# A recommendation tower on one core: four-sample interaction, a chain divided over quarter steps, scaling on POOL, float32 projection

## The chip, the core and the metric

The kernel runs on one core of a Trainium2 chip. The metric is the device time of one execution in microseconds. TensorE is called PE, VectorE DVE, ScalarE ACT, GpSimd POOL, and SyncE SP; SP issues the plain DMAs, POOL the indirect ones (gathers).

## The reference

For each of 2048 samples, 26 embedding rows of 64 floats are gathered from 26 tables. Each row is projected to 128 features and normalised, the 26 rows are mixed to 32, normalised again over the 32, and joined by the normalised dense vector; the pairwise products of these 33 vectors go through a linear layer, a layer norm and three more layers.

```python
x = layer_norm(dense_t @ Wd.T, gd, bd)
y = layer_norm(jnp.einsum('bnd,ed->bne', sparse_t, Ws), gs, bs)
y = jnp.einsum('bne,pn->bep', y, Wsi)
y = layer_norm(y, gsi, bsi)
T = jnp.concatenate([x[:, None, :], jnp.swapaxes(y, 1, 2)], axis=1)
Z = jnp.einsum('bnd,bmd->bnm', T, T)
out = layer_norm(Z[:, TRIL_I, TRIL_J] @ Wl.T, gl, bl)   # the first 384 columns are used
h = jnp.concatenate([out, r_dense_t], axis=1)
h = jnp.maximum(h @ W_top1 + b_top1, 0.0)
h = jnp.maximum(h @ W_top2 + b_top2, 0.0)
y = h @ W_top3
```

## The kernel before, in words

There are 16 tiles of 128 samples. A tile's rows are 13 chunks of 128 rows, each chunk twice 64 floats wide (one half for each 64 samples of the tile), in two buffers `rows` that alternate. A tile is worked in four quarters (chunks 0 to 3, 4 to 6, 7 to 9, 10 to 12). Each engine has a program written out by hand, a list of steps per quarter w (lines 464 to 492 for DVE, 711 to 744 for PE, 886 to 925 for ACT), and semaphores order them; an engine runs its own list strictly in order.

POOL (lines 529 to 553): per chunk it adds the tables' first rows to the ids of both halves (L545, 128x2 integers), waits for that sum on a semaphore (L547), counts (L548), and issues two gathers (L549) of 128 rows of 64 floats. So there are 208 additions and 416 gathers. From tile 2 on a tile's gathers wait until the tile before last is scaled.

A quarter then runs so: PE transposes its chunks (`turn`, L617), ACT copies them out (L801), PE multiplies them by a 128x128 gram matrix (L623), DVE multiplies by the rows and sums (L382, L391), which gives each row's variance without the projection; ACT takes the root (L809), DVE the reciprocal (L400) and scales the rows (`scale_rows`, L407). PE mixes the scaled rows of all samples of the quarter (`mix`, L634). The mixed sums are split into a high and a low part, as float32r: ACT keeps the high part (L818), DVE the low one (L417), for each half of 64 partitions in turn, so that both parts stand over 128 partitions. PE projects them with two weights, `proj_hi` and `proj_lo` (L643, L644), DVE adds a bias (L425), ACT squares (L787), DVE sums (L435), ACT roots (L793), DVE takes the reciprocal (L442) and scales into `r_vec` (L450). PE multiplies each sample's 34 vectors by themselves (`interact`, L657): 32 samples in a quarter, each by one product of 32 columns of weights and 35 moving columns, four samples beside each other on the array. ACT copies the result into `zs` (L825). A float32 product is two passes in the trace, a transpose or a float32r product one.

All this happens in quarter w, but for what follows the square (L435 to L657, L825), which is done in quarter w + 1. When a tile's four quarters are in `zs`, SP moves it to DRAM (L514) and back, transposed, into `zd` (seven moves, L520). PE runs the linear layer (L670, ten passes of 512 columns), ACT and DVE the norm (L845 to L856, L462), PE the transposes (L677), the first layer (L690, 40 passes of 128 columns, of which 16 take the dense inputs), the second (L701, 16) and the third (L708, 4); these are placed in the quarters of the following two tiles.

Before the first quarter there is preparation: weights are centred, and the dense vectors are projected and normalised for all samples (lines 277 to 351, 559 to 586, 749 to 761). The first `turn` waits for its end. Lines 598, 591 and 607 (sums of x, folded biases) run in quarters 0 to 4.

Of the kernel before, what the change touches and what calls it, by code (L numbers as in the profile page):

```python
# [24 lines left out]
P = 128  # L25
# [33 lines left out]
STAGES = QUARTERS + 2 * BANKS  # L59
ZQUADS = SPB * 2 // QUAD  # L60
Z_MOVES = len(PLACES) * 16
Z_OUT = 1 * 16
# [24 lines left out]
def block_rows(k):  # L87
    return PLACES[k][0], PROJ - PLACES[k][1]

# [8 lines left out]
def tower(nc, io):  # L98
    with ExitStack() as ctx:
# [21 lines left out]
        proj_hi = sb("proj_hi", [P, E], F32R)  # L121
        proj_lo = sb("proj_lo", [P, E], F32R)
# [27 lines left out]
        ids = [sb(f"ids{i}", [P, 2 * CHUNKS], I32) for i in range(2)]  # L150
# [7 lines left out]
        mixed = sb("mixed", [P, 2, 2, BANK], F32R)  # L158
# [5 lines left out]
        r_vec = sb("r_vec", [P, QUADS, QUAD, ITEMS])  # L164
        zs = sb("zs", [P, BLOCKS, QUADS, STEPS])
# [20 lines left out]
        ids_seen = sem("ids_seen")  # L186
# [19 lines left out]
        mix_hi = sem("mix_hi")  # L206
        mix_lo = sem("mix_lo")
# [37 lines left out]
        def over_tiles(eng, body):  # L245

            body(0, 0, True, True, False, False)  # L250
            body(1, 1, True, True, True, False)
            body(2, 0, True, True, True, True)
            body(3, 1, True, True, True, True)
            with eng.Fori(2, TILES // 2 - 1) as i:
                body(i * 2, 0, True, True, True, True)
                body(i * 2 + 1, 1, True, True, True, True)
            body(TILES - 2, 0, True, True, True, True)
            body(TILES - 1, 1, False, True, True, True)
            body(TILES, 0, False, False, True, True)
            body(TILES + 1, 1, False, False, False, True)  # L260


        @block.vector
        def _(dve):
# [21 lines left out]
            step(v.tensor_tensor(gs_row[:], ws_t[:], gs_row[:], ALU.mult))  # L286
            step(v.tensor_copy(proj_hi[:], gs_row[:]))
            step(v.tensor_tensor(proj_lo[:], gs_row[:], proj_hi[:].bitcast(F32), ALU.subtract))
# [27 lines left out]
            step(v.memset(r_vec[:, :, :, ONE:X], 1.0))  # L316
            step(v.memset(r_vec[:, :, :, PAD:ITEMS], 0.0))
# [58 lines left out]
            def square_form(k):  # L376
                t, q = divmod(k, BANKS)
                dve.wait_ge(gram_done, k + 1)
                if t:
                    dve.wait_ge(mix_done, min(k - 2, BANKS * t))  # L380
                a, b = GROUPS[q][0], GROUPS[q][-1] + 1
                v.tensor_tensor(scaled[:, a:b, :], bank_g[:, 0:(b - a) * P].rearrange("p (c n) -> p c n", n=P),  # L382
                                rows[t % 2][:, a:b, :], ALU.mult).then_inc(quad_done, 1)

            def row_mean_square(k):
# [5 lines left out]
                v.tensor_reduce(row_var[:, 2 * a:2 * b], scaled[:, a:b, :].rearrange("p c (a d) -> p (c a) d", d=D),  # L391
                                AX_X, ALU.add).then_inc(var_done, 1)

            def row_reciprocal(k):
                t, q = divmod(k, BANKS)
                dve.wait_ge(row_std_done, k + 1)
                if t:
                    dve.wait_ge(rows_scaled, k - 3)
                a, b = GROUPS[q][0], GROUPS[q][-1] + 1
                v.reciprocal(row_r[:, 2 * a:2 * b], row_std[:, 2 * a:2 * b]).then_inc(rstd_done, 1)  # L400

            def scale_rows(k):
                t, q = divmod(k, BANKS)
                dve.wait_ge(rstd_done, k + 1)
                dve.wait_ge(var_done, k + 1)
                a, b = GROUPS[q][0], GROUPS[q][-1] + 1
                v.tensor_tensor(scaled[:, a:b, :].rearrange("p c (a d) -> p (c a) d", d=D),  # L407
                                rows[t % 2][:, a:b, :].rearrange("p c (a d) -> p (c a) d", d=D),
                                row_r[:, 2 * a:2 * b].rearrange("p (n o) -> p n o", o=1)
                                .broadcast_to([P, 2 * (b - a), D]), ALU.mult).then_inc(rows_scaled, 1)  # L410

            def keep_low(k, blk):
# [607 lines left out]
```

## Time and profile before

| | |
|---|---|
| median of 3 runs | 757.07 us (755.62 to 759.71) |
| the profiled execution | 757.49 us |
| its span, first to last instruction | 755.7 us |
| mean granted clock of TensorE | 0.928 of full speed |

The profile is one execution. An engine is busy while an instruction of it runs; waiting, register instructions and the issue of moves aren't counted. The chain of work that ended last goes back from the last instruction to what released each step. "issue" in it is time in which an engine waited for nothing that the profile shows; POOLq and SPq are the instruction queues of POOL and SP. The idle time in brackets in a timeline is that just before the instruction, with what ended it. Ends of PE's instructions are modelled.

### The profile page before, as it was taken

How to read it: one execution, taken by the hardware profiler on the slowest of the kernel's cores; microseconds unless marked ns; L12 is line 12 of the kernel's file. 1: busy time of each engine (PE TensorE's matmuls, PEld its weight loads, DVE VectorE, ACT ScalarE, POOL GpSimd, SP SyncE). 2: the span in 40 equal slices, each digit the busy share in tenths (PEclk: the TensorE clock that was granted, in tenths of full speed). 3: DMA queues.
4: the chain of work that ended last, by engine and by line, in shares of the span. 5: the costliest groups of instructions: out<-in, count | busy, mean ns of one | idle time of the engine just before them, and what ended most of it. 6: DMA issues, size and time to landing. Idle time of an engine off the chain costs nothing.

```text
span 755.7 us, 18142 instructions
## 1 busy us (share of the span) xinstructions
PE 571.0 (76%) x6783; PEld 439.8 (58%) x6783; DVE 501.6 (66%) x837; ACT 333.6 (44%) x791; POOL 462.1 (61%) x628
## 2 busy tenths in 40 slices
PE   3676767777878787878778786778778787777866
PEld 3544645656665665756565655657565566656544
DVE  3756677777777777777766675766776676766720
ACT  0325444444545545444544453544443543544422
POOL 5666666666666666666666666666666666666300
PEclk9666879999999999999989998989999998999999
DMA  8311121212121211112121211212121211212010
GB/s 298 121 21 21 20 68 20 69 21 68 20 69 20 69 23 51 38 20 70 21 69 22 67 20 20 70 22 68 20 69 20 56 35 20 70 21 68 12 50 0
DMA packets 27203, 36.43 MB, mean 48 GB/s; under 512 B 8918, under 2 KB 17776, under 8 KB 26608
## 3 DMA queue, kind: packets, MB, share of 16 engines
q0 software_dynamic: 13312, 13.66, 10.3%
q1 hardware_dynamic: 13808, 21.65, 8.4%
q8 instruction: 54, 0.88, 0.5%
q14 instruction: 29, 0.23, 0.1%
HBM read 26.09 MB, written 9.18 MB: 47 GB/s over the span
## 4 chain that ended last, share of the span: by engine, by line
POOL 49%; issue 43%; PE 3%; DMA 2%; POOLq 1%; DVE 1%; ACT 1%; SPq 0%; DVEq 0%
POOL rows L549 42%; POOL ids L545 7%; PE bank_z L670 1%; DMA zx<-zs 1%; PE bank_d L690 1%; POOLq L547 1%; POOLq L548 0%; DMA rows<-in_table,ids 0%; DMA row_base<-in_row_base 0%; PE bank_z L708 0%; PE bank_z L701 0%; SPq L520 0%; DMA zd<-zx 0%; PE bank_a L634 0%; DVE y_var L435 0%
## 5 line engine op out<-in xcount | busy, mean ns | idle before, releaser
L549 POOL DMA_INDIRECT rows<-in_table,ids x416 | 410.6, 987 | 237.6 <-POOL ids L545 165.9
L417 DVE TENSOR_TENSOR mixed<-bank_a,mixed 64x512 fp32r<-64x512 f32 x128 | 88.2, 689 | 91.5 <-ACT mixed L818 87.0
L818 ACT CAST mixed<-bank_a 64x512 fp32r<-64x512 f32 x128 | 74.3, 581 | 133.9 <-PE bank_a L634 132.3
L634 PE MATMUL bank_a<-wsi_b,scaled 128*128 128x192 f32 (+3 forms) x512 | 91.9, 325 | 46.4 <-DVE scaled L407 46.3
L634 PEld LDWEIGHTS bank_a<-wsi_b,scaled 128*128 128x128 f32 x512 | 79.7, 198 | 77.4 <-DVE scaled L407 76.6
L623 PE MATMUL bank_z<-gram,rows_t 128*128 128x128 f32 x416 | 71.9, 319 | 50.5 <-ACT rows_t L801 50.3
L435 DVE TENSOR_REDUCE y_var<-y_sq 128x32 f32<-128x1024 f32 x64 | 78.1, 1220 | 44.5 <-ACT y_sq L787 44.5
L787 ACT ACTIVATE y_sq<-y 128x512 f32<-128x512 f32 x128 | 80.6, 630 | 60.6 <-DVE y L425 54.3
L623 PEld LDWEIGHTS bank_z<-gram,rows_t 128*128 128x128 f32 x416 | 59.9, 219 | 64.3 <-ACT rows_t L801 64.3
L450 DVE TENSOR_TENSOR r_vec<-y,y_r 128x512 f32<-128x512 f32 x128 | 88.1, 689 | 2.2
L670 PE MATMUL bank_z<-wl,zd 128*128 128x512 f32 x160 | 78.6, 622 | 3.7 <-DMA zd<-zx 3.7
L382 DVE TENSOR_TENSOR scaled<-bank_z,rows 128x512 f32<-128x512 f32 (+1 forms) x64 | 37.8, 591 | 46.1 <-PE bank_z L623 42.7
L643 PE MATMUL bank_b<-mixed,proj_hi 128*128 128x512 f32 x64 | 33.4, 522 | 37.4 <-DVE mixed L417 37.4
L690 PE MATMUL bank_d<-z_t,w 128*128 128x128 f32 x384 | 59.6, 297 | 2.2 <-ACT z_t L862 2.2
L809 ACT ACTIVATE row_std<-row_var,eps 128x8 f32<-128x8 f32 (+1 forms) x64 | 19.2, 300 | 92.1 <-DVE row_var L391 92.1
L657 PE MATMUL bank_z<-r_vec 128*32 128x35 f32 x4096 | 58.2, 203 | 0.9 <-DVE r_vec L450 0.5
L690 PEld LDWEIGHTS bank_d<-z_t,w 128*128 128x128 f32 x384 | 54.4, 213 | 2.7 <-issue 2.6
L545 POOL TENSOR_TENSOR ids<-ids_all,row_base 128x2 int32<-128x2 int32 x208 | 51.3, 246 | 7.6 <-DMA row_base<-in_row_base 3.2
L670 PEld LDWEIGHTS bank_z<-wl,zd 128*128 128x128 f32 x160 | 45.3, 302 | 17.4 <-DMA zd<-zx 3.9
L657 PEld LDWEIGHTS bank_z<-r_vec 128*32 128x32 f32 x4096 | 48.1, 112 | 11.8 <-issue 4.8
L617 PE MATMUL bank_z<-ident,rows 128*128 128x128 f32 x208 | 37.6, 298 | 21.2 <-DMA rows<-in_table,ids 19.0
L425 DVE TENSOR_TENSOR y<-bank_b,y_bias 128x512 f32<-128x512 f32 x64 | 44.3, 692 | 8.5 <-PE bank_b L644 2.6
(106 smaller groups left out, 747.7 us busy)
## 6 DMA issues: line engine op xcount, KB each, us to landing
zx<-zs SPq DMA_DIRECT2D x16, 560.0 KB, 3.2
rows<-in_table,ids POOLq DMA_INDIRECT x416
dense_t<-in_dense_t SPq DMA_DIRECT2D x1, 2048.0 KB, 8.5
wl<-in_wl SPq DMA_DIRECT2D x1, 1280.0 KB, 13.3
w<-in_w SPq DMA_DIRECT2D x1, 1280.0 KB, 16.1
zd<-zx SPq DMA_DIRECT2D x16, 80.0 KB
wsi_b<-in_wsi_b SPq DMA_DIRECT2D x1, 1248.0 KB, 11.4
zd<-zx SPq DMA_DIRECT2D x16, 70.0 KB
```

The costliest lines, as they stand in the source:

```text
L417: v.tensor_tensor(mixed[other, k % 2, blk, :], bank_m[own, :], mixed[own, k % 2, blk, :].bitcast(F32), ALU.subtract).then_inc(mix_lo, 1)
L435: v.tensor_reduce(y_var[:, k % BANKS, :], y_sq[:, k % 2, :, :].rearrange("e a (s p) -> e (a s) p", p=PROJ), AX_X, ALU.add).then_inc(y_var_ ...
L450: ins = v.tensor_tensor(r_vec[:, quad:quad + SPB // QUAD, :, Y0:PAD], y[:, k % 2, blk, :].rearrange("e (g s p) -> e g s p", g=SPB // QUAD, ...
L545: nc.gpsimd.tensor_tensor(ids[par][:, n:n + 2], ids_all[:, bass.ds(t * (2 * CHUNKS) + n, 2)], row_base[:, n:n + 2], ALU.add).then_inc(ids_ ...
L549: nc.gpsimd.indirect_dma_start(rows[par][:, c, D * blk:D * (blk + 1)], None, io["table"], bass.IndirectOffsetOnAxis(ap=ids[par][:, n:n + 1 ...
L623: mm = pe.matmul(bank_g[:, n * P:(n + 1) * P], rows_t[:, c, :], gram[:], start=True, stop=True)
L634: mm = pe.matmul(bank_m[:, o:o + num * PROJ], scaled[:, c, :], wsi_b[:, w0:w0 + num, :], start=(n == 0), stop=(n == len(wins) - 1), skip_g ...
L657: mm = pe.matmul(bank_i[PROJ * s:PROJ * (s + 1), n * ITEMS:(n + 1) * ITEMS], own[:, Y0:PAD], own, start=True, stop=True)
L670: mm = pe.matmul(bank_l, zd[:, :, s], wl[:, s, :], start=(s == 0), stop=(s == STEPS - 1))
L690: mm = pe.matmul(bank_d[:, k * TILE:(k + 1) * TILE], w1[:, c, k * P:(k + 1) * P], z_t[:, c, :] if c < 3 else dense[c - 3], start=(c == 0), ...
L787: nc.scalar.activation(y_sq[:, k % 2, blk, :], y[:, k % 2, blk, :], ACT.Square).then_inc(y_squared, 1)
L818: nc.scalar.copy(mixed[own, k % 2, blk, :], bank_m[own, :]).then_inc(mix_hi, 1)
```

## The change

- POOL adds the tables' first rows to all ids in one instruction ahead of the gathers. DVE's `scale_rows` goes; POOL scales, one half chunk (128x64) ahead of each gather, 18 half chunks behind it. There is no loop any more, all 416 steps are written out.
- The variance's products go into a buffer `quad` of their own, where they stood in `scaled` before.
- The chain of a quarter is divided: mixing and projection are done 3 quarter steps after the turn, bias, square and sum 4, root's reciprocal, scaling and interaction 5; the linear layer's first steps 11 steps after a tile's first quarter, and so on. The dense part of the first layer is issued ahead of the rest.
- The mixed sums are kept by one float32 copy of 128x512 on ACT; there is no low part on DVE. The projection is one float32 product over 64 rows for each half.
- The interaction takes four samples in one product: `r_vec` has the four samples innermost, the weights are 128 columns, the moving side 140, and the result holds all pairs of the four samples. Eight such products in a quarter, in batches of 3, 3 and 2 that share one bank, with a copy by ACT after each (420, 420 and 280 columns). `zs` keeps all pairs, and SP picks a sample's own ones by four moves in place of one.

```diff
-STAGES = QUARTERS + 2 * BANKS
-ZQUADS = SPB * 2 // QUAD
+STAGES = QUARTERS + 4 * BANKS
+LAG_M, LAG_Y, LAG_R = 3, 4, 5
+LINEAR, DENSE = 11, 12
+ROWS_PER_LANE = TILES * 2 * CHUNKS
+SCALE_LAG = CHUNKS + 5
+ZBATCH = [3, 3, 2]
+ZCOLS = QUAD * ITEMS
 Z_MOVES = len(PLACES) * 16
-Z_OUT = 1 * 16
+Z_OUT = QUAD * 16
...
+def tile_of(w, first):
+    return (w - first) // BANKS
+
+
+def due(w, first):
+    return (w - first) % BANKS == 0 and 0 <= tile_of(w, first) < TILES
...
+        quad = sb("quad", [P, 4, 2 * D])
...
-        mixed = sb("mixed", [P, 2, 2, BANK], F32R)
+        mixed = sb("mixed", [P, 2, BANK])
...
-        r_vec = sb("r_vec", [P, QUADS, QUAD, ITEMS])
-        zs = sb("zs", [P, BLOCKS, QUADS, STEPS])
+        r_vec = sb("r_vec", [P, QUADS, ITEMS, QUAD])
+        zs = sb("zs", [P, QUAD, BLOCKS, QUADS, STEPS])
...
-            def scale_rows(k):
...
-            def keep_low(k, blk):
...
-                    r_vec[:, quad:quad + SPB // QUAD, :, Y0:PAD],
+                    r_vec[:, quad:quad + SPB // QUAD, Y0:PAD, :].rearrange("e g p s -> e g s p"),
...
+                if LAG_R <= w < QUARTERS + LAG_R:
+                    y_reciprocal(w - LAG_R)
+                    y_scale(w - LAG_R, 0)
+                    y_scale(w - LAG_R, 1)
+                if LAG_Y <= w < QUARTERS + LAG_Y:
+                    keep_y(w - LAG_Y, 0)
+                    keep_y(w - LAG_Y, 1)
...
-                sp.dma_start(zx.rearrange("j p k g i -> (j p) k g i"), zs[:]).then_inc(z_out, 16)
+                for j in range(QUAD):
+                    sp.dma_start(zx[j], zs[j:P:QUAD, j, :, :, :]).then_inc(z_out, 16)
...
+            def scale_half(m):
+                t, n = divmod(m, 2 * CHUNKS)
+                c, blk = divmod(n, 2)
+                q = group_of(c)
+                if n == 2 * GROUPS[q][0]:
+                    pool.wait_ge(rstd_done, BANKS * t + q + 1)
+                    if t:
+                        pool.wait_ge(mix_done, min(BANKS * (t - 1) + q + 2, BANKS * t))
+                half = slice(D * blk, D * (blk + 1))
+                nc.gpsimd.tensor_tensor(scaled[:, c, half], rows[t % 2][:, c, half],
+                                        row_r[:, n:n + 1].broadcast_to([P, D]), ALU.mult).then_inc(rows_scaled, 1)
...
+            for m in range(ROWS_PER_LANE + SCALE_LAG):
+                if m >= SCALE_LAG:
+                    scale_half(m - SCALE_LAG)
...
-                    if blk == 0:
-                        nc.gpsimd.tensor_tensor(ids[par][:, n:n + 2], ids_all[:, bass.ds(t * (2 * CHUNKS) + n, 2)],
-                                                row_base[:, n:n + 2], ALU.add).then_inc(ids_ready, 1)
-                        pool.wait_ge(ids_ready, t * CHUNKS + c + 1)
-                        pool.sem_inc(ids_seen, 1)
...
+                        pool.wait_ge(rows_scaled, m - 2 * (2 * CHUNKS) + 1)
                     nc.gpsimd.indirect_dma_start(
-                        rows[par][:, c, D * blk:D * (blk + 1)], None, io["table"],
-                        bass.IndirectOffsetOnAxis(ap=ids[par][:, n:n + 1], axis=0)).then_inc(gathered[par][group_of(c)], 16)
-
-            over_tiles(pool, gather)
+                        rows[t % 2][:, c, D * blk:D * (blk + 1)], None, io["table"],
+                        bass.IndirectOffsetOnAxis(ap=ids_all[:, m:m + 1], axis=0)).then_inc(gathered[t % 2][q], 16)
...
-                    pe.matmul(bank_y[blk][:], proj_hi[:], mixed[:, k % 2, blk, :], start=True, stop=False)
-                    pe.matmul(bank_y[blk][:], proj_lo[:], mixed[:, k % 2, blk, :], start=False, stop=True)\
+                    half = slice(D * blk, D * (blk + 1))
+                    pe.matmul(bank_y[blk][:], gs_row[half, :], mixed[half, k % 2, :], start=True, stop=True)\
...
-                for n in range(ZQUADS):
-                    for s in range(QUAD):
-                        own = r_vec[:, ZQUADS * q + n, s, :]
-                        mm = pe.matmul(bank_i[PROJ * s:PROJ * (s + 1), n * ITEMS:(n + 1) * ITEMS],
-                                       own[:, Y0:PAD], own, start=True, stop=True)
+                if k or batch:
+                    pe.wait_ge(zs_kept, len(ZBATCH) * k + batch)
+                if batch == 0:
+                    pe.wait_ge(r_ready, k + 1)
+                first = q * (2 * SPB // QUAD) + sum(ZBATCH[:batch])
+                for n in range(ZBATCH[batch]):
+                    four = r_vec[:, first + n, :, :].rearrange("e i s -> e (i s)")
+                    mm = pe.matmul(bank_i[:, n * ZCOLS:(n + 1) * ZCOLS], four[:, Y0 * QUAD:PAD * QUAD], four,
+                                   start=True, stop=True)
...
+                if w < QUARTERS:
                     turn(w)
-                if top and q == 0:
-                    turn_z(tile - 2)
-                if top and q == 2:
-                    second_layer(tile - 2)
-                if top and q == 3:
-                    third_layer(tile - 2)
-                if new:
+                if LAG_M <= w < QUARTERS + LAG_M:
+                    mix(w - LAG_M)
+                if w < QUARTERS:
                     gram_product(w)
+                if LAG_R <= w < QUARTERS + LAG_R:
+                    interact(w - LAG_R, 0)
                 if w < 4:
                     add_up_x(w)
                 if w == 1:
                     fold()
                 if w == 4:
                     fold_bl()
-                if top and q == 0:
-                    first_layer(tile - 2, range(0, 2))
-                if top and q == 1:
-                    first_layer(tile - 2, range(2, 4))
-                if 1 <= tile <= TILES and q == 2:
-                    linear(tile - 1, range(0, 2))
-                if 1 <= tile <= TILES and q == 3:
-                    linear(tile - 1, range(2, STEPS))
-                if new:
-                    mix(w)
-                if old:
-                    interact(w - 1)
-                if new:
-                    project(w)
+                if due(w, LINEAR + 2):
+                    turn_z(tile_of(w, LINEAR + 2))
+                if due(w, LINEAR + 3):
+                    first_layer(tile_of(w, LINEAR + 3))
+                if due(w, LINEAR + 5):
+                    second_layer(tile_of(w, LINEAR + 5))
+                if due(w, LINEAR + 6):
+                    third_layer(tile_of(w, LINEAR + 6))
+                if due(w, LINEAR) and tile_of(w, LINEAR) < TILES - 1:
+                    linear(tile_of(w, LINEAR), range(0, 3))
+                if due(w, LINEAR + 1):
+                    linear(tile_of(w, LINEAR + 1), range(3 if tile_of(w, LINEAR + 1) < TILES - 1 else 0, STEPS))
+                if LAG_R <= w < QUARTERS + LAG_R:
+                    interact(w - LAG_R, 1)
+                if LAG_M <= w < QUARTERS + LAG_M:
+                    project(w - LAG_M)
+                if LAG_R <= w < QUARTERS + LAG_R:
+                    interact(w - LAG_R, 2)
+                if due(w, DENSE):
+                    first_dense(tile_of(w, DENSE))
...
-                own = slice(D * blk, D * (blk + 1))
-                nc.scalar.copy(mixed[own, k % 2, blk, :], bank_m[own, :]).then_inc(mix_hi, 1)
-
-            def keep_z(k):
+                    act.wait_ge(y_done, 2 * (k - 1))
+                nc.scalar.copy(mixed[:, k % 2, :], bank_m[:]).then_inc(mix_kept, 1)
...
+                first, n = q * (2 * SPB // QUAD) + sum(ZBATCH[:batch]), ZBATCH[batch]
+                nc.scalar.copy(zs[:, :, :, first:first + n, :],
+                               bank_i[:, 0:n * ZCOLS].rearrange("p (g k i j) -> p j k g i", g=n, j=QUAD, k=BLOCKS))\
...
```

## Rows read from the trace of the kernel before

**Rows 1.** The page: span; busy time of each engine; chain by engine.
```profile
span 755.7 us, 18142 instructions
...
PE 571.0 (76%) x6783; PEld 439.8 (58%) x6783; DVE 501.6 (66%) x837; ACT 333.6 (44%) x791; POOL 462.1 (61%) x628
...
POOL 49%; issue 43%; PE 3%; DMA 2%; POOLq 1%; DVE 1%; ACT 1%; SPq 0%; DVEq 0%
```

**Rows 2.** Timeline of POOL: start us, us, engine, line, operation [idle before, releaser].
```profile
4.76 1.09 POOL L549 DMA_INDIRECT rows<-in_table,ids  x1 [0.95 <-POOL ids L545]
...
307.47 0.96 POOL L549 DMA_INDIRECT rows<-in_table,ids  x1 [0.81 <-POOL ids L545]
308.74 0.94 POOL L549 DMA_INDIRECT rows<-in_table,ids  x1 [0.30 <-issue]
309.70 0.20 POOL L545 TENSOR_TENSOR ids<-ids_all,row_base 128x2 int32<-128x2 int32 x1
310.71 0.96 POOL L549 DMA_INDIRECT rows<-in_table,ids  x1 [0.81 <-POOL ids L545]
...
706.53 0.95 POOL L549 DMA_INDIRECT rows<-in_table,ids  x1 [0.30 <-issue]
```

**Rows 3.** Chain that ended last, stretch 304 to 312 us: start us, us, what.
```profile
307.84 0.03 POOLq L547
...
309.94 0.02 POOLq L548
309.95 0.76 issue
```

**Rows 4.** Timeline of POOL, its first instructions.
```profile
0.25 0.10 POOL L1012 MEMSET const-float32-0.0<- 128x1 f32 x1 [0.25 <-issue]
0.28 0.10 POOL L1012 MEMSET const-float32-1.0<- 128x1 f32 x1
```

**Rows 5.** Timeline, 19 to 23 us, of DVE and POOL.
```profile
19.82 2.76 DVE L314 TENSOR_TENSOR wsi_b<-wsi_b,means 128x2496 f32<-128x2496 f32 x1
...
20.10 2.52 POOL L545 TENSOR_TENSOR ids<-ids_all,row_base 128x2 int32<-128x2 int32 x1
```

**Rows 6.** Groups by line and shape, DVE: busy us, mean ns | idle before.
```profile
L450 DVE TENSOR_TENSOR r_vec<-y,y_r 128x512 f32<-128x512 f32 x128 | 88.1, 689 | 2.2
...
L407 DVE TENSOR_TENSOR scaled<-rows,row_r 128x512 f32<-128x512 f32 x16 | 11.1, 692 | 0.5
...
L366 DVE TENSOR_TENSOR b<-bank_z,cols 128x4 f32<-128x4 f32 x1 | 0.2, 154 | 0.0
```

**Rows 7.** Timeline of the first quarter, PE and DVE.
```profile
33.39 1.12 PE L617 MATMUL bank_z<-ident,rows 128*128 128x128 f32 x4 [2.22 <-DVE x_t L334]
...
39.20 0.20 DVE L400 RECIPROCAL row_r<-row_std 128x8 f32<-128x8 f32 x1 [0.37 <-ACT row_std L809]
```

**Rows 8.** Timeline of PE, 311 to 319 us.
```profile
311.01 1.95 PE L701 MATMUL bank_z<-h,w 128*128 128x128 f32 x16
...
312.80 0.83 PE L623 MATMUL bank_z<-gram,rows_t 128*128 128x128 f32 x6
...
313.47 1.99 PE L670 MATMUL bank_z<-wl,zd 128*128 128x512 f32 x4
...
316.55 1.36 PE L634 MATMUL bank_a<-wsi_b,scaled 128*128 128x96 f32 x8 [1.09 <-DVE scaled L407]
...
317.84 1.02 PE L657 MATMUL bank_z<-r_vec 128*32 128x35 f32 x64
```

**Rows 9.** Timeline of the last tile, PE and SP's queue.
```profile
709.86 0.55 PE L617 MATMUL bank_z<-ident,rows 128*128 128x128 f32 x3 [0.81 <-DMA rows<-in_table,ids]
...
724.00 0.76 PE L657 MATMUL bank_z<-r_vec 128*32 128x35 f32 x64 [0.55 <-DVE r_vec L450]
...
725.22 0.34 SPq L514 DMA_DIRECT2D zx<-zs  x1
...
730.34 2.58 SPq L520 DMA_DIRECT2D zd<-zx  x7
```

More of the change, by code:

```diff
@@ L243, in tower @@
         block = ctx.enter_context(nc.Block())
[L245 to L260, printed above, removed]
         @block.vector
@@ L886, in _ @@
             for w in range(STAGES):
-                tile, q = divmod(w, BANKS)
-                new, old = w < QUARTERS, 1 <= w <= QUARTERS
-                top = 2 <= tile <= TILES + 1
-                if old:
-                    square(w - 1, 0)
-                    square(w - 1, 1)
-                if new:
-                    keep_turned(w)
-                if top and q == 0:
-                    keep_turned_z(tile - 2)
-                if old:
-                    y_root(w - 1)
-                if new:
+                if LAG_R < w <= QUARTERS + LAG_R:
+                    keep_z(w - LAG_R - 1, 2)
+                if due(w, LAG_R + BANKS) and w < QUARTERS + LAG_R:
+                    place_x(tile_of(w, LAG_R + BANKS) + 1)
+                if w < QUARTERS:
+                    keep_turned(w)
+                if LAG_M <= w < QUARTERS + LAG_M:
+                    keep_mixed(w - LAG_M)
+                if LAG_Y <= w < QUARTERS + LAG_Y:
+                    square(w - LAG_Y, 0)
+                if LAG_Y <= w < QUARTERS + LAG_Y:
+                    square(w - LAG_Y, 1)
+                if due(w, LINEAR + 4):
+                    relu_1(tile_of(w, LINEAR + 4))
+                if due(w, LINEAR + 6):
+                    relu_2(tile_of(w, LINEAR + 6))
+                if due(w, LINEAR + 7):
+                    keep_out(tile_of(w, LINEAR + 7))
+                if LAG_R <= w < QUARTERS + LAG_R:
+                    keep_z(w - LAG_R, 0)
+                if w < QUARTERS:
                     row_root(w)
+                if due(w, LINEAR + 2):
+                    scale_z(tile_of(w, LINEAR + 2))
                 if w < 4:
@@ L906, in _ @@
                     centre_linear()
-                if 1 <= tile <= TILES and q == 1:
-                    place_sum_x(tile - 1)
-                if 1 <= tile <= TILES and q == 3:
-                    linear_root(tile - 1)
-                if top and q == 2:
-                    relu_2(tile - 2)
-                if top and q == 3:
-                    keep_out(tile - 2)
-                if new:
-                    keep_high(w, 0)
-                    keep_high(w, 1)
-                if 1 <= tile <= TILES and q == 3:
-                    scale_z(tile - 1)
-                if old:
-                    keep_z(w - 1)
-                if new and q == 0:
-                    place_x(tile)
-                if top and q == 1:
-                    relu_1(tile - 2)
+                if w == 0:
+                    place_x(0)
+                if LAG_R <= w < QUARTERS + LAG_R:
+                    keep_z(w - LAG_R, 1)
+                if LAG_Y <= w < QUARTERS + LAG_Y:
+                    y_root(w - LAG_Y)
+                if due(w, LINEAR - 1):
+                    place_sum_x(tile_of(w, LINEAR - 1))
+                if due(w, LINEAR + 1):
+                    linear_root(tile_of(w, LINEAR + 1))
+                if due(w, LINEAR + 2):
+                    keep_turned_z(tile_of(w, LINEAR + 2))
 def column(a, n=1):
```

153 lines of the change are left out of this document (57 added, 96 removed).

## The prediction, made before the changed kernel was run

> **What bounds the kernel now.** I read the chain that ended last first: POOL holds 49% of it and "issue", gaps in which POOL waits for nothing the profile shows, 43% [rows 1]. No other engine reaches 4%, although PE is busy 76% of the span, more than POOL (61%) [rows 1]. Busy share is not the bound here; the pace of the gathers is. The timeline of POOL shows that pace: the first gather starts at 4.76 us, the last (there are 416) at 706.53 [rows 2], so (706.53 - 4.76) / 415 = 1.691 us from one to the next. An undisturbed pair takes 310.71 - 307.47 = 3.24 us [rows 2], 1.62 each; the remaining 0.07 is disturbance. A pair consists of 1.27 from gather to gather, 0.96 from gather to the id addition, and 1.01 from that to the next gather, because the gather must wait for its ids. After the last gather the kernel needs another 49.2 us.
>
> **The sum for the changed kernel** has three terms: when POOL can pass its first scaling, 397 POOL iterations (one scaling, one gather) up to the last gather, and the drain.
>
> First term. The 208 id additions become one of 128x416 ahead of the first gather. It costs between 0.20 us (the 128x2 addition [rows 2]) and 0.69 (DVE at 128x512 [rows 6]) and is covered: 18 gathers at 1.27 are done by 4.8 + 0.7 + 23 = 28 us, and then POOL's program has the first scaling, which waits for the first quarter's reciprocal. That instruction ends at 39.40 [rows 7], after a chain that the change doesn't touch (first turn at 33.39). Behind this wait all later gathers are queued, and POOL loses some 11 us, which it can afford only if it is faster afterwards. The 19th gather starts at about 39.4 + 0.5 = 39.9.
>
> Later scalings wait for reciprocals too, but ten or more iterations after their rows were issued: 15 us, against 3.3 from issue to the turn that it releases (706.53 to 709.86 [rows 2, 9]) and 6.0 from turn to reciprocal [rows 7]. I cost those waits at nothing; if PE falls behind by over 6 us, they cost what it is behind. The waits for old scalings and for the previous mixing have long been satisfied.
>
> Second term, one iteration. From gather to the instruction behind it: 0.96 [rows 2]. The scaling is 128x64 on POOL, which no row shows. The ends are 0.20 for two elements [rows 2] and 0.69, DVE with eight such halves at once [rows 6]. On DVE, 4 elements take 0.154 and 512 take 0.692, 1.06 ns per element; POOL's small addition takes 1.3 times DVE's. 0.20 + 62 x 1.06 x 1.3 ns = 0.29. I take that, as 64 elements lie nearer to two than to 512. By the Trainium skill, GPSIMD Engine Reference, section 3.1, a two-input elementwise instruction there needs about 2.6 cycles of 1.2 GHz per element, and section 4.1 advises against such work on this engine. No run here shows it; by it the scaling would take an estimated 0.33, and the total below would be 747.
>
> Then the gap between scaling and gather. A gather that follows a gather starts 0.30 after its end, with nothing to wait for; an addition that follows a gather starts 0.02 after it [rows 2]. Those are my ends. The 0.76 behind the present id addition [rows 3] is more, but there the queue holds the gather until the ids are ready; here the queue is free: it ran an instruction at 307.84, 0.37 into a gather [rows 3], so the next gather can be prepared while scaling runs. What remains is the gather's own start, 0.30, less what of the scaling's recorded time is only its completion: the first two memsets start 0.03 apart although each takes 0.10 [rows 4], so 0.07. I take 0.23.
>
> Disturbance: an id addition that began during a DVE instruction with two operands in SBUF lasted 2.52 us instead of 0.20, and ended 0.04 after it [rows 5]. Per quarter DVE now issues one such L407 and two L450 of up to 0.69 [rows 6]; the change takes L407 away and leaves two of three, so 0.07 becomes 0.05. Its ends are 0 and 0.07.
>
> Iteration: 0.96 + 0.29 + 0.23 + 0.05 = 1.53 us; 397 of them 607.4.
>
> Third term, the drain. Work on PE now lies three (mixing, projection) and five quarters (interaction) behind the turn, so when the last turn starts, PE must still run four mixings, four projections and six interactions in order before the last sample is interacted. Prices per pass: 0.122 at 128 columns (1.95 / 16), 0.50 at 512 (1.99 / 4); mixing 1.36 per quarter [rows 8]. The new interaction is 8 products of 140 columns, two passes each as the gram has: 16 x 0.122 x 140/128 = 2.13, instead of about 1.0 for 64 small passes [rows 8]. The projection is 4 passes at 0.50 = 2.0. So 4 x 1.36 + 6 x 2.13 + 4 x 2.0 + one turn and gram 1.1 + the top work due in those stages (two linears of 5.0, two second layers of 1.95, 16 dense and 24 other passes of the first layer 4.9, the rest 0.9) = 47.0 us. Now it is 724.76 - 709.86 = 14.9 [rows 9]. Behind it come 755.7 - 724.76 = 30.9 as before, less 1.95 for dense passes issued ahead, plus 3 x 0.34 for the three further moves on SP's queue [rows 9]. Drain: 3.3 + 47.0 + 30.0 = 80.3, 31 more than now.
>
> Span = 39.9 + 607.4 + 80.3 = 727.6. The profiled execution took 757.49 for a span of 755.7, so 1.8 is added: **729 us**, 3.7% less; the median of the runs, 757.07, is only 0.4 below that execution. Equal time comes at (755.7 - 120.2) / 397 = 1.60 us per iteration.
>
> **What costs or gives nothing by this sum.** DVE loses scaling and the low halves, and ACT one of two copies; both have room (66% and 44% [rows 1]) and don't set the pace, so the relief is worth nothing as long as POOL sets it. ACT's larger copies of the interaction lie in the same room. zs has one buffer, and the next tile's first copy waits until four moves are out; one needs 5.1 us (725.22 to 730.34 [rows 9]). It is hidden by PE's dense passes, turn, mixing, gram and first three products (about 5.3); uncovered it would cost some 1 us per tile, 13 in all.
>
> **The rivals.**
> *Scaling costs POOL more than the ids did* (slower). Place: each of 397 iterations. If POOL needs twice DVE's time per element (0.20 + 62 x 2.1 ns = 0.33), the gather shows its full 0.30, and disturbance stays at 0.07, an iteration is 1.66 and the time 39.9 + 659 + 80.3 + 1.8 = 781. It decides from 1.60 on, because only then is the drain not repaid. For it: gather after gather shows 0.30 with the queue free. Against: it needs all three terms near their high ends. Beyond 1.66 (scaling at 0.69) I see little, 1 in 20.
> *PE becomes the bound* (faster still). Per quarter: turn 0.40, gram 0.79, mixing 1.36, interaction 2.13, projection 2.0, and a quarter of a tile's top work (12.7) 3.2: 9.9 us, where POOL at 1.53 needs 6.5 x 1.53 = 9.9. If the gather starts 0.02 behind the scaling, POOL waits for PE: 39.4 + 64 x 9.86 + 30.9 - 12.7 (the last tile's top work, counted twice) + 1.8 = 690. It decides below 1.43 per iteration.
> *The saving is eaten exactly*: at 1.59 to 1.61 the faster pace just pays for 11 us at the start and 31 at the end: 757.
>
> **How the numbers follow.** A measurement of this kernel can tell about 0.5%, 3.8 us, from no change. POOL-paced near 1.53 (1.47 to 1.59, 705 to 753): 0.34. PE bound, 688 to 705: 0.24. Both are faster: 0.58. Same: 0.11. Slower: 0.31, mostly 761 to 788. The range 688 to 788 leaves out the far end of the scaling and a PE better than its rows; the likeliest case alone has 705 to 753.
>
> **What would show it.** Right: scalings of about 0.29, gathers 1.5 us apart, no release of a scaling by DVE after the first tile, first scaling near 39.4, the last gather near 647, 80 us behind it. Wrong: gathers over 1.6 apart; POOL idle with DVE's reciprocal as releaser in every quarter (then PE or its partners set the pace); interaction passes well off 0.13; a drain near 50, which would mean that PE was not filled by its lag.

## The result, and the profile after

The changed kernel takes 747.71 us (median of 9 runs, 746.22 to 749.17) against 756.83 of the kernel before: a ratio of 0.988 [0.986, 0.990]. So it is faster, by 1.2% where 3.7% were forecast. The profiled execution took 747.82 us for a span of 745.8.

The page after: span, engines, the chain of work that ended last, and the groups of POOL's two instructions and of DVE's scaling into `r_vec`.

```profile
span 745.8 us, 11519 instructions
...
PE 623.1 (84%) x3711; PEld 504.1 (68%) x3711; DVE 406.9 (55%) x643; ACT 337.3 (45%) x855; POOL 584.6 (78%) x837
...
POOL 70%; issue 12%; PE 11%; ACT 3%; DVE 2%; DMA 1%; SPq 0%; POOLq 0%; DVEq 0%; ACTq 0%
...
L525 POOL DMA_INDIRECT rows<-in_table,ids_all x416 | 442.5, 1064 | 68.3 <-POOL scaled L506 53.8
...
L506 POOL TENSOR_TENSOR scaled<-rows,row_r 128x64 f32<-128x64 f32 x416 | 140.9, 340 | 20.7 <-DVE row_r L389 13.2
L421 DVE TENSOR_TENSOR r_vec<-y,y_r 128x512 f32<-128x512 f32 x128 | 133.1, 1123 | 2.3
```

POOL still sets the pace, but now by work: it holds 70% of the chain, and "issue" has gone from 43% to 12% [rows 1]. PE is busier than POOL and holds 11%. The line to look at is the last: one scaling into `r_vec` takes 1.12 us on average, where it took 0.69 [rows 6], with the same number of elements.

POOL's timeline after: the first scaling, three undisturbed iterations, a disturbed one, and the last gather. The DVE line among them is the pair of scalings that ran during the disturbed gather.

```profile
38.90 0.29 POOL L506 TENSOR_TENSOR scaled<-rows,row_r 128x64 f32<-128x64 f32 x1 [9.52 <-DVE row_r L389]
39.34 0.98 POOL L525 DMA_INDIRECT rows<-in_table,ids_all  x1 [0.15 <-issue]
...
401.55 0.99 POOL L525 DMA_INDIRECT rows<-in_table,ids_all  x1 [0.16 <-POOL scaled L506]
402.55 0.31 POOL L506 TENSOR_TENSOR scaled<-rows,row_r 128x64 f32<-128x64 f32 x1
403.02 0.99 POOL L525 DMA_INDIRECT rows<-in_table,ids_all  x1 [0.16 <-POOL scaled L506]
404.02 0.31 POOL L506 TENSOR_TENSOR scaled<-rows,row_r 128x64 f32<-128x64 f32 x1
404.40 2.04 DVE L421 TENSOR_TENSOR r_vec<-y,y_r 128x512 f32<-128x512 f32 x2
404.49 1.73 POOL L525 DMA_INDIRECT rows<-in_table,ids_all  x1 [0.16 <-POOL scaled L506]
406.24 0.30 POOL L506 TENSOR_TENSOR scaled<-rows,row_r 128x64 f32<-128x64 f32 x1
...
666.01 0.98 POOL L525 DMA_INDIRECT rows<-in_table,ids_all  x1 [0.16 <-POOL scaled L506]
```

An undisturbed iteration, 401.55 to 403.02, takes 1.47: gather and step to the scaling 1.00, scaling 0.31, gap 0.16. The gather at 404.49 falls into DVE's pair and lasts 1.73 in place of 0.98. From the 19th gather to the last an iteration takes (666.01 - 39.34) / 397 = 1.579, so 0.11 of it is disturbance (what an iteration lasts beyond 1.467, the undisturbed mean), 44 us in all. Counted over POOL's timeline, 84 of the 397 iterations last over 1.6 us, mostly about 2.0; the 115 that overlap with the scaling into `r_vec` hold all of the 44 us, the other 282 none. About two thirds of it lie in gathers, a third in POOL's own scalings.

### The profile page after: what moved, and what is told of

The parts are those of the page before. It is cut to its first block, busy times and chain, and to the rows that moved or that the text cites. A ratio compares the mean times of both kernels' runs of the same rounds, so it can differ in the third digit from the quotient of the medians.

```text
span 745.8 us, 11519 instructions
## 1 busy us (share of the span) xinstructions
PE 623.1 (84%) x3711; PEld 504.1 (68%) x3711; DVE 406.9 (55%) x643; ACT 337.3 (45%) x855; POOL 584.6 (78%) x837
## 3 DMA queue, kind: packets, MB, share of 16 engines
q0 software_dynamic: 13312, 13.66, 10.3%
## 4 chain that ended last, share of the span: by engine, by line
POOL 70%; issue 12%; PE 11%; ACT 3%; DVE 2%; DMA 1%; SPq 0%; POOLq 0%; DVEq 0%; ACTq 0%
POOL rows L525 53%; POOL scaled L506 17%; PE bank_z L632 2%; PE bank_z L645 2%; PE bank_d L670 2%; PE bank_z L680 1%; DMA dense_t<-in_dense_t 1%; DVE r_vec L421 1%; PE bank_d L662 1%; PE bank_a L608 1%; PE bank_b L618 1%; PE bank_z L548 1%; PE bank_z L597 0%; DVE x_t L323 0%; ACT y_sq L735 0%
## 5 line engine op out<-in xcount | busy, mean ns | idle before, releaser
L525 POOL DMA_INDIRECT rows<-in_table,ids_all x416 | 442.5, 1064 | 68.3 <-POOL scaled L506 53.8
L632 PEld LDWEIGHTS bank_z<-r_vec 128*128 128x128 f32 x1024 | 148.2, 204 | 81.5 <-ACT zs L804 51.4
L804 ACT COPY zs<-bank_z 128x420 f32<-128x420 f32 (+1 forms) x192 | 92.2, 480 | 210.8 <-PE bank_z L632 203.7
L632 PE MATMUL bank_z<-r_vec 128*128 128x140 f32 x1024 | 175.1, 307 | 12.0 <-ACT zs L804 7.2
L506 POOL TENSOR_TENSOR scaled<-rows,row_r 128x64 f32<-128x64 f32 x416 | 140.9, 340 | 20.7 <-DVE row_r L389 13.2
L421 DVE TENSOR_TENSOR r_vec<-y,y_r 128x512 f32<-128x512 f32 x128 | 133.1, 1123 | 2.3
L371 DVE TENSOR_TENSOR quad<-bank_z,rows 128x512 f32<-128x512 f32 (+1 forms) x64 | 37.8, 590 | 105.7 <-PE bank_z L597 105.6
L618 PE MATMUL bank_b<-mixed,gs_row 64*128 64x512 f32 x128 | 79.9, 707 | 0.0
L618 PE MATMUL bank_c<-mixed,gs_row 64*128 64x512 f32 x128 | 79.8, 707 | 0.0
L796 ACT COPY mixed<-bank_a 128x512 f32<-128x512 f32 x64 | 37.5, 586 | 50.7 <-PE bank_a L608 50.7
```

The source lines that it names most:

```text
L421: ins = v.tensor_tensor(r_vec[:, quad:quad + SPB // QUAD, Y0:PAD, :].rearrange("e g p s -> e g s p"), y[:, k % 2, blk, :].rearrange("e (g ...
L506: nc.gpsimd.tensor_tensor(scaled[:, c, half], rows[t % 2][:, c, half], row_r[:, n:n + 1].broadcast_to([P, D]), ALU.mult).then_inc(rows_sca ...
L525: nc.gpsimd.indirect_dma_start(rows[t % 2][:, c, D * blk:D * (blk + 1)], None, io["table"], bass.IndirectOffsetOnAxis(ap=ids_all[:, m:m + ...
L618: pe.matmul(bank_y[blk][:], gs_row[half, :], mixed[half, k % 2, :], start=True, stop=True)\
L632: mm = pe.matmul(bank_i[:, n * ZCOLS:(n + 1) * ZCOLS], four[:, Y0 * QUAD:PAD * QUAD], four, start=True, stop=True)
L804: nc.scalar.copy(zs[:, :, :, first:first + n, :], bank_i[:, 0:n * ZCOLS].rearrange("p (g k i j) -> p j k g i", g=n, j=QUAD, k=BLOCKS))\
```

## The experiments

Two questions: why POOL loses 44 us and not 20, and what each part of the change is worth. All nine runs in one table; "iteration" is the mean from the 19th gather to the last of the profiled execution, "drain" the span behind the last gather's start.

| kernel | time, us | ratio to before | last gather | iteration | drain |
|---|---|---|---|---|---|
| changed kernel | 747.7 | 0.988 [0.986, 0.990] | 666.0 | 1.579 | 79.8 |
| 1 `r_vec` written in order | 748.2 | 0.987 [0.982, 0.992] | 666.7 | 1.582 | 80.3 |
| 2 `r_vec` scaling with one operand in PSUM | 703.7 | 0.929 [0.924, 0.934] | 619.8 | 1.462 | 83.0 |
| 3 rows scaled on DVE | 663.1 | 0.875 [0.871, 0.880] | 554.3 | 1.322 | 110.3 |
| 4 before, ids summed once | 740.0 | 0.977 [0.971, 0.982] | 620.2 | 1.489 | 117.7 |
| 5 four-sample interaction undone | 716.7 | 0.949 [0.946, 0.952] | 645.0 | 1.525 | 69.2 |
| 6 high and low parts put back | 747.0 | 0.989 [0.987, 0.991] | 661.1 | 1.566 | 86.0 |
| 7 = 3 and 5 together | 618.6 | 0.819 [0.817, 0.820] | 546.2 | 1.303 | 72.6 |
| 8 = 7 with high and low parts | 624.5 | 0.825 [0.822, 0.829] | 547.1 | 1.305 | 75.2 |
| 9 = 7 with lags 2, 3, 4 | 609.9 | 0.805 [0.800, 0.809] | 545.0 | 1.300 | 63.1 |

**1. The order in which the scaling walks.** The elements are taken in the order in which `r_vec` holds them, so that the writes are side by side and the reads jump.

```diff
-                    r_vec[:, quad:quad + SPB // QUAD, Y0:PAD, :].rearrange("e g p s -> e g s p"),
-                    y[:, k % 2, blk, :].rearrange("e (g s p) -> e g s p", g=SPB // QUAD, p=PROJ),
...
+                    r_vec[:, quad:quad + SPB // QUAD, Y0:PAD, :],
+                    y[:, k % 2, blk, :].rearrange("e (g s p) -> e g p s", g=SPB // QUAD, p=PROJ),
...
```

> The scaling into r_vec walks its elements in the order in which r_vec stores them (the four samples innermost), so writes are contiguous and the reads of y and of its reciprocals jump instead; the rest of the changed kernel stays. Theory A: the jumping write is what took this instruction from 0.69 us to 1.05 and more, and every lost microsecond of POOL stems from its length. Then it is back at about 0.7, POOL's excess over 1.467 us per iteration falls from 44 us to about 44 x 1.4 / 2.1 = 29, and the time to about 733. Theory B: a jump on either side costs the same; the instruction stays near 1.05 or above and the time at 748. Theory C: it is long because it waits for POOL; then its minimum is 0.7 already but its mean stays over 1.

Nothing moved: 748.2 us, and the instruction still takes 1.05 on average (1.01 to 1.18). A jump on the reading side costs nearly what it cost on the writing side (1.12 on average).

```profile
L421 DVE TENSOR_TENSOR r_vec<-y,y_r 128x512 f32<-128x512 f32 x128 | 129.1, 1050 | 2.3
```

**2. One operand out of SBUF.** In all quarters but the last, the scaling multiplies by the next quarter's projection in PSUM in place of the reciprocals, and waits for that projection; the place of the result and the first operand are as before.

```diff
+                if k < QUARTERS - 1:
+                    dve.wait_ge(y_done, 2 * (k + 1) + blk + 1)
...
+                        bank_y[blk][:].rearrange("e (g s p) -> e g s p", g=SPB // QUAD, p=PROJ), ALU.mult)
```

> The scaling into r_vec (all quarters but the last) takes its second operand from the PSUM bank of the next quarter's projection in place of the reciprocals in SBUF, so that it multiplies by other values than the reference; count, order and writes of its elements stay. Theory A (POOL loses its time to DVE instructions with two operands in SBUF): POOL's iteration is 1.467 throughout, the last gather starts at 39.3 + 397 x 1.467 = 622, and the time is near 704, or up to 715 if PE now holds POOL back. The rival (POOL's long gathers come from something else that happens at that time, moves of zs or the writes themselves): iterations stay at 1.58 and the time at 748. If the scaling itself stays at 1.05 or more, its length is the write's; if it falls to 0.7, it was waiting for POOL.

703.7 us. POOL's and DVE's timeline of this kernel, 401 to 405 us:

```profile
402.03 0.98 POOL L534 DMA_INDIRECT rows<-in_table,ids_all  x1 [0.16 <-POOL scaled L515]
403.02 0.31 POOL L515 TENSOR_TENSOR scaled<-rows,row_r 128x64 f32<-128x64 f32 x1
403.07 1.07 DVE L423 TENSOR_TENSOR r_vec<-y,bank_b 128x512 f32<-128x512 f32 x1
403.49 0.98 POOL L534 DMA_INDIRECT rows<-in_table,ids_all  x1 [0.16 <-POOL scaled L515]
403.99 1.05 DVE L423 TENSOR_TENSOR r_vec<-y,bank_c 128x512 f32<-128x512 f32 x1
```

DVE's instructions are as long as before, and the gather beside them is not lengthened. The mean iteration is 1.462, and one of the 397 is over 1.6; 93 gathers began during one of these DVE instructions, and all took what an undisturbed one takes. So the whole of POOL's loss comes from a DVE instruction with both operands in SBUF, and DVE's 1.05 to 1.1 us is its own time, not a wait for POOL.

How the loss comes about, the changed kernel's trace shows, if the pair's two instructions are taken singly (the first of each pair, and what POOL did around it):

```profile
181.23 0.98 POOL L525 DMA_INDIRECT rows<-in_table,ids_all  x1 [0.16 <-POOL scaled L506]
182.07 1.07 DVE L421 TENSOR_TENSOR r_vec<-y,y_r 128x512 f32<-128x512 f32 x1
182.24 0.92 POOL L506 TENSOR_TENSOR scaled<-rows,row_r 128x64 f32<-128x64 f32 x1
...
404.40 1.10 DVE L421 TENSOR_TENSOR r_vec<-y,y_r 128x512 f32<-128x512 f32 x1
```

A gather that already ran when the DVE instruction began, as the one at 181.23, lost nothing (38 of them, 0.98 to 0.99 each). A scaling that began early in the DVE instruction ended with it: the one at 182.24 at 183.16, DVE's at 183.14 (32 of 34 such scalings within 0.03 us). A gather that began in it ended 0.73 us behind its end: the one at 404.49 at 406.22, DVE's at 405.50 (0.71 to 0.74 for 56 of 57). The Trainium skill (SBUF — State Buffer, "Who interferes with whom") says that a DVE instruction with two SBUF inputs contends with a GpSimd instruction that reads SBUF, and that one with at most one such input, outside its two-port modes, does not; its "Summary: rules for kernel authors" adds that the second of the two to issue is blocked until the first finishes. The trace agrees with each: 44 us against none, and 88 of these 91 POOL instructions held until DVE's was over; what held them was the single DVE instruction, not the pair.

**3. The rows scaled on DVE again.** POOL then only gathers; DVE scales a quarter in one instruction behind its reciprocal, as in the kernel before, and all else of the change stays.

```diff
+            def scale_rows(k):
...
+                    scale_rows(w)
...
-                if m >= SCALE_LAG:
-                    scale_half(m - SCALE_LAG)
```

> POOL's scaling is undone: DVE scales a quarter's rows after their reciprocal as the kernel before did, and POOL only gathers. POOL needs 1.26 to 1.3 us per gather and is no longer the bound. If PE's work is what comes next, the prediction's rival says 690 (quarters of 9.9 us); as the two halves of the projection ran beside each other, 1.1 us in place of 2.0, a quarter needs about 9.0 and the time may be 635 to 660. If DVE's chain or the copies of the interaction hold the quarter instead, it is 700 or more. If POOL's scaling cost nothing, the time stays at 748.

663.1 us, 85 less than the changed kernel, somewhat above the 635 to 660 that stood there. POOL never waits for another engine after its first ids, its gathers stand 1.32 apart, and PE is the bound. This kernel's chain, and the busy time of one stretch (PE, PEld, DVE, ACT, POOL, then granted clock, DMA share and GB/s; PE is busy 94.23 of 100 us):

```profile
PE 66%; POOL 17%; issue 8%; ACT 5%; DMA 2%; DVE 1%; SPq 1%; ACTq 0%; DVEq 0%; POOLq 0%
```

```profile
350.00:450.00 100.00, 94.23 (x612) 76.92 (x612) 71.02 (x114) 54.58 (x138) 76.86 (x76) 0.97 0.23 53
```

**4. The kernel before with its ids summed once.** One instruction ahead of the gathers, gathers written out; a quarter's rows are released when that quarter, not the whole tile, is scaled.

```diff
...
-                    if blk == 0:
-                        nc.gpsimd.tensor_tensor(ids[par][:, n:n + 2], ids_all[:, bass.ds(t * (2 * CHUNKS) + n, 2)],
-                                                row_base[:, n:n + 2], ALU.add).then_inc(ids_ready, 1)
-                        pool.wait_ge(ids_ready, t * CHUNKS + c + 1)
...
+            pool.wait_ge(ids_ready, 1)
+            for m in range(TILES * 2 * CHUNKS):
...
```

> The kernel before with one part of the change alone: all ids are summed in one instruction ahead of the gathers, which then follow each other without additions and waits, written out. POOL alone would need 4.6 + 416 x 1.3 = 545 us. If the kernel before had no other bound close by, it lands at 600 to 640. If its undivided quarter (turn to projection in one go, about 9.9 us from turn to turn) is the next bound, the time is 33 + 64 x 9.9 + 46 = 713, below the changed kernel's 748. If the divided chain was needed for any gain, it stays at 750 or above.

740.0 us: less than the changed kernel, which does this too, but far from 713. POOL's waits of this kernel, and a piece of its chain:

```profile
POOL rows L544 <- issue: 117.5, 380, 1.0
POOL rows L544 <- DVE scaled L407: 99.1, 35, 4.0
```

```profile
306.77 0.57 DVE scaled L407
...
307.39 1.35 PE bank_a L627 x8
308.76 0.59 ACT mixed L811
309.37 0.70 DVE mixed L417
310.11 0.50 PE bank_b L636
...
316.65 0.57 DVE scaled L407
```

The gathers run 1.25 apart (median) and wait 99 us for old rows to be scaled: the undivided quarter, in which mixing, high part, low part and projection follow each other, goes round in 316.65 - 306.77 = 9.88 us here. That is one of the short rounds: from the first scaling of a quarter (39.6 us) to the last (695.2) a round takes 10.4 on average (10.2 from the third tile on). The 0.5 above the 9.9 of the forecast, over 63 rounds, is 32 us, about what 740 is above 713. This is the bound behind the gathers; experiment 8 shows what dividing the chain is worth.

**5. The four-sample interaction undone.** 32 small products (64 passes), one copy and one move again; a sample's vectors side by side in `r_vec`.

```diff
-        r_vec = sb("r_vec", [P, QUADS, ITEMS, QUAD])
+        r_vec = sb("r_vec", [P, QUADS, QUAD, ITEMS])
...
-                    four = r_vec[:, first + n, :, :].rearrange("e i s -> e (i s)")
...
+                    for s in range(QUAD):
+                        own = r_vec[:, first + n, s, :]
```

> The changed kernel with one part undone: the four-sample interaction goes back to 64 small products, one copy and one move per quarter, and the buffer of the normalised vectors has a sample's vectors side by side again, so that the instruction that scales them writes without a jump. Theory (POOL's loss of 44 us comes from the length of DVE's scaling, 1.1 us where the prediction took 0.69): that instruction falls to about 0.69, the loss on POOL from 44 us to between 20 (0.05 per iteration, the prediction's term) and 29 (44 x 0.69 / 1.05), and six interactions in the drain get shorter by about 1 us each: 747.7 less 15 to 24 less 6 = 718 to 727. Rival (the loss hangs on how many such instructions there are, not on how long they last): POOL keeps its 44 us, and only the drain gets shorter: 742.

716.7 us, just below the 718 to 727 that stood there. The groups of this kernel's page that answer to the lines of the changed kernel, and a gather beside DVE's pair:

```profile
L525 POOL DMA_INDIRECT rows<-in_table,ids_all x416 | 427.1, 1027 | 68.6 <-POOL scaled L506 53.3
...
L422 DVE TENSOR_TENSOR r_vec<-y,y_r 128x512 f32<-128x512 f32 x128 | 87.8, 727 | 2.3
```

```profile
400.26 1.42 DVE L422 TENSOR_TENSOR r_vec<-y,y_r 128x512 f32<-128x512 f32 x2
400.68 1.26 POOL L525 DMA_INDIRECT rows<-in_table,ids_all  x1 [0.16 <-POOL scaled L506]
```

The pair takes 1.42 in place of 2.04, and the gather beside it 1.26 in place of 1.73. The iteration falls to 1.525, the disturbance to 0.058 (over 1.467), 23 us in all. Of the 31 us, 397 x (1.579 - 1.525) = 21 come from the gathers and 10.6 from the drain. The loss follows the length of DVE's instructions, not their number.

**6. High and low parts put back.** ACT's two copies, DVE's 128 low parts, the two-weight projection.

```diff
...
-                    pe.matmul(bank_y[blk][:], gs_row[half, :], mixed[half, k % 2, :], start=True, stop=True)\
+                    pe.matmul(bank_y[blk][:], proj_hi[:], mixed[:, k % 2, blk, :], start=True, stop=False)
+                    pe.matmul(bank_y[blk][:], proj_lo[:], mixed[:, k % 2, blk, :], start=False, stop=True)\
...
```

> The changed kernel with one part undone: the mixed sums are again split into a high part (ACT, two copies) and a low part (DVE) and projected with two weights as float32r. The prediction's claim was that DVE's and ACT's relief is worth nothing while POOL sets the pace: 748, within 0.5%, iteration unchanged at 1.58, the drain longer by up to 4 x 1.0 us if the two-weight projection takes longer on PE than the float32 one of 1.1 us. Rival (the relief is worth something, because the low parts lengthen DVE's quarter and delay its reciprocals, for which POOL waits, or stop POOL themselves): 128 low parts that each hold POOL for 0.3 us or more give 785 or more.

747.0 us, the same time. The engines of this kernel:

```profile
PE 604.6 (81%) x3711; PEld 526.9 (71%) x3711; DVE 509.6 (68%) x773; ACT 383.2 (51%) x919; POOL 581.5 (78%) x837
```

DVE is busy 510 us, not 407, and the iteration is no longer for it (1.566). The low parts read PSUM and SBUF, as the instructions of experiment 2 do, and hold no gather up: the 116 iterations that overlap with low parts alone take 1.46. The drain was 6 us longer and the last gather 5 earlier, in an execution 2 us above the median, so the equal time is two changes that cancel. Most of the 5 is less disturbance; why it was less is not shown.

**7. Experiments 3 and 5 together.**

> The experiment with DVE scaling the rows (663 us) with the four-sample interaction undone as well. Theory (there PE sets the pace: it was busy 88% of the span, and 110 us lay behind the last gather): an interaction of about 1.0 us per quarter in place of 2.4 takes 85 us from PE, so the gathers alone at 1.27 set the pace: the last gather near 535, some 65 behind it, 600 to 615 in all. Rival (the waits between PE, DVE and ACT within a quarter set the pace): 650 to 663, PE idle between its steps.

618.6 us, a little above the forecast, 129 less than the changed kernel. The gathers set the pace again, 1.303 apart, and wait for hardly anything but themselves (POOL's waits of this kernel):

```profile
POOL rows L535 <- issue: 125.5, 412, 0.3
...
POOL rows L535 <- DVE scaled L398: 0.9, 3, 0.3
```

The median is 1.249; the other 0.054, some 21 us, are again gathers that began during a DVE instruction with both operands in SBUF, now the scaling of the rows and that into `r_vec`.

**8. Experiment 7 with the high and low parts.**

> The 618.6 us version (DVE scaling the rows, four-sample interaction undone) with the high and low parts and the two-weight projection put back as well. Against the kernel before with its ids summed once (740 us) it then differs by the division of the chain over quarter steps, the buffer of the variance's products and the dense passes issued ahead, so it prices the division. Theory (the division is what frees PE, DVE and ACT of each other's waits, and DVE's 88 us of low parts still fit in: 400 + 88 of 619 us): 615 to 630, gathers 1.30 apart. Rival (the float32 projection and its single copy are what shortened the quarter): 700 or more, with gathers waiting for old rows to be scaled.

624.5 us. Against experiment 4 the division of the chain, with the products' own buffer and the dense passes issued ahead, is worth 115 us here. The float32 projection with its single copy is worth 6 us once POOL no longer scales (experiments 7 and 8), and nothing as long as it does (experiment 6).

**9. Experiment 7 with shorter lags.**

```diff
-LAG_M, LAG_Y, LAG_R = 3, 4, 5
-LINEAR, DENSE = 11, 12
+LAG_M, LAG_Y, LAG_R = 2, 3, 4
+LINEAR, DENSE = 10, 11
```

> The 618.6 us version with the chain divided less far: mixing and projection 2 quarter steps behind the turn in place of 3, what follows 3 and 4 in place of 4 and 5, the linear layer 10 in place of 11. Theory (a lag's only price is the work that it leaves for the drain: one mixing 1.3, one projection 1.1, one interaction 0.8 less): 615, gathers still 1.30 apart. Rival (the scaled rows come too late for mixing at two steps, so PE waits in every quarter): above 625, with mixing released by DVE's scaling.

609.9 us, the fastest version: 0.805 of the kernel before. The gathers are as they were, the drain is 9.5 us shorter, more than the 3.2 of the work moved out of it. The last turn and the next second layer show why (PE's timeline, experiment 7 first, then 9):

```profile
552.23 0.55 PE L601 MATMUL bank_z<-ident,rows 128*128 128x128 f32 x3
...
561.12 2.05 PE L691 MATMUL bank_z<-h,w 128*128 128x128 f32 x16
```

```profile
547.53 0.55 PE L601 MATMUL bank_z<-ident,rows 128*128 128x128 f32 x3 [0.60 <-DMA rows<-in_table,ids_all]
...
550.48 2.05 PE L691 MATMUL bank_z<-h,w 128*128 128x128 f32 x16
```

With lags of 2, 3 and 4, PE waited for the rows; with 3, 4 and 5 it came to them 552.23 - 546.16 = 6.1 us after the last gather's start, against 2.6: 3.5 of the 9.5 us. The rest is work: from the turn to the second layer PE needed 561.12 - 552.23 = 8.9 us in experiment 7 and 550.48 - 547.53 = 3.0 in 9. The 5.9 between them are the 3.0 of the mixing, projection and interaction and another 2.9 of the linear layer, which the expectation had left out. Why PE came late to the rows in experiment 7 stays open; its granted clock up to there was lower as well (0.95 against 1.00 from 100 us to the last gather).

## Why the prediction came out as it did

The span was to be 39.9 + 607.4 + 80.3 = 727.6; it was 39.3 + 626.7 + 79.8 = 745.8. The miss of 18 us is the second term, and in it one size: the disturbance was 24 us more than taken, and the undisturbed iteration gave 5 of them back.

- **First term, held.** The 19th gather started at 39.34 (39.9), behind a scaling that had waited 9.5 us for the first reciprocal. The one id addition took 0.98 us, above its ends of 0.20 and 0.69, but was covered, as the prediction said.
- **The undisturbed iteration, held.** 1.467 against 0.96 + 0.29 + 0.23 = 1.48. That the sum is so close is in part luck, as its parts missed both ways: gather and step took 1.00 (0.96), the scaling 0.305 (0.29), and the gap 0.16, lower than the 0.23 taken and within its ends. By the Trainium skill, GPSIMD Engine Reference, section 3.1, the scaling was an estimated 0.33; the trace lies between this and the 0.29 by DVE's price, nearer to the latter. The total by the Trainium skill's figure, 747, was met by chance, as it puts the extra time on the scaling, and it lay in the disturbance.
- **The disturbance is the step that failed.** The prediction said that the change "takes L407 away and leaves two of three, so 0.07 becomes 0.05", with ends of 0 and 0.07. It measured 0.11: 44 us in place of 20. The mechanism was the right one (experiment 2: one operand in PSUM, and it is gone), but each of the two was priced from a row of the old layout, 0.69 [rows 6], though the change lays `r_vec` out anew. The four-sample layout makes DVE's elements jump, on whichever side (experiment 1), and the instruction takes 1.05 to 1.12. With the layout undone (experiment 5) the disturbance is 0.058. That is the predicted term; the layout makes up the other half.
- **The drain, held in sum and not in its parts.** The last turn began 3.1 us behind the last gather's start (3.3), the last interaction ended 50.5 us behind the turn (47.0), and 26.1 came behind it (30.0). The projection was mis-priced: PE's timeline after shows both halves at once.

```profile
403.13 0.69 PE L618 MATMUL bank_b<-mixed,gs_row 64*128 64x512 f32 x1
403.14 0.69 PE L618 MATMUL bank_c<-mixed,gs_row 64*128 64x512 f32 x1
403.66 0.59 PE L618 MATMUL bank_b<-mixed,gs_row 64*128 64x512 f32 x1
403.67 0.59 PE L618 MATMUL bank_c<-mixed,gs_row 64*128 64x512 f32 x1
404.19 0.74 PE L632 MATMUL bank_z<-r_vec 128*128 128x140 f32 x4
...
713.04 0.95 PE L632 MATMUL bank_z<-r_vec 128*128 128x140 f32 x6 [1.94 <-DVE r_vec L421]
```

  Four passes take 404.19 - 403.13 = 1.06 us and not 2.0, 4 us less over four quarters. The Trainium skill (TensorEngine Tiling (Array Packing), "Key Properties") says that different tiles of the array can run in parallel; for these halves of 64 rows the trace agrees. Behind the last interaction the three further moves cost none of the 1.0 taken for them (from the first move out to the first back 724.04 - 720.14 = 3.9 us, where one move took 5.1), and the last linear layer took 4.4 (728.43 to 732.84), where it had taken 7.0 with another tile's third layer in it (734.19 to 741.18). What made the drain longer again are waits the sum had left out, such as the 1.94 for DVE's scaling in the last line: eight waits of 0.2 to 2.4, 8 us in all. The interactions held their price: 2.20 us from start to start, summed over a quarter's three batches, where 2.13 was taken.
- **Relief of DVE and ACT worth nothing while POOL sets the pace: held** in the total, by experiment 6, for the low parts and copies. What the prediction left out is that the change also lengthens an instruction of DVE, and that was not free: it reaches POOL through SBUF, not through a semaphore.
- **The rivals.** The slower one needed scaling, gap and disturbance near their high ends; only the disturbance went there, and past it. PE did not become the bound, as POOL's 6.5 x 1.579 = 10.3 us per quarter lies above PE's. Experiment 3 gives that pace: its turns stand 8.8 us apart (64 turns from 32.59 to 588.36), not 9.9, with the cheaper projection; by the prediction's own sum, which spreads the drain over the quarters, it is (663.1 - 39.4 - 30.9 + 12.7 - 1.8) / 64 = 9.4.

Where the gain went: the division of the chain, with what goes along with it, is worth 115 us where DVE scales the rows (experiments 4 and 8), but the change gives the scaling to POOL, which was the bound already. Put there, it costs 85 us against DVE (experiment 3), and 98 us without the four-sample interaction (716.7 - 618.6, experiments 5 and 7). The four-sample interaction costs 31 us beside it and 44 without it.

## What to carry to other kernels

When one engine sets the pace, price every change by what it does to that engine's own queue: here the freed DVE could take the scaling, one instruction per quarter, where POOL took 0.30 us and a gap for each half chunk. An instruction of another engine can lengthen that queue without any semaphore, so a change of layout has to be priced on the instructions that read and write it, not only on the one it was made for. And a lag is paid for in the drain: take the smallest that still hides the waits (here 2, 3 and 4 did; less was not tried).

## What was not expected of the hardware

- A float32 multiplication of 128x512 on DVE takes 0.69 us with its elements side by side and 1.05 to 1.12 when either the result or the operand jumps.
- While that instruction runs with both operands in SBUF, a gather that begins ends behind it, by 0.73 us in the changed kernel (0.81 in experiment 1, 0.86 in 5), and a multiplication of POOL that begins early in it ends with it or shortly behind (0.0 to 0.15). A gather or multiplication that already runs loses nothing. With one operand in PSUM, at the same length, it holds up neither.
- A gather starts 0.16 us behind a multiplication of POOL, but 0.30 behind another gather.
